# Expert merge: two sums in two successive tiles, ahead of the output bias

### Which function is being tuned?

```python
scores = xf @ gate_w + gate_b
topk_s, topk_i = jax.lax.top_k(scores, TOP_K)          # TOP_K = 2
comb = zeros_like(scores).at[arange(n)[:, None], topk_i].add(topk_s)
h = maximum(einsum('nd,edh->neh', xf, w1) + b1, 0.0)
eo = einsum('neh,ehd->ned', h, w2) + b2
out = einsum('ne,ned->nd', comb, eo)
```

### What was edited?

`merge(b)` is split in two functions. `add_picked(b)` (the sum of the two weighted rows) stands in tile 42 + 2b, `add_own(b)` (the sum with `x5`) in tile 43 + 2b. Both now stand between `add_b1(m+1)` and `add_b2(m)`; the merge stood behind `add_b2(m)`. SyncE's store of the block's output and the load of the `x5` of block b + 4 move one tile later.

```diff
 # SyncE
             for m in range(N + 1):
...
-                for b in merged_after(m - 1) + merged_after(N) * (m == N):
+                for b in merged_after(m - 2):
                     store_out(b)
                     if b + GR < B:
                         load_x5(b + GR)
+            for b in merged_after(N - 1) + merged_after(N):
+                store_out(b)
+                if b + GR < B:
+                    load_x5(b + GR)
 # VectorE
-            def merge(b):
+            def add_picked(b):
                 dve.wait_ge(weighted, b + 1)
                 if b >= 2:
                     dve.wait_ge(out_stored[b % 2], 16 * (b // 2))
                 v.tensor_tensor(y[b % 2][:, :, :], pick[b % GR][:, :, 0, :], pick[b % GR][:, :, 1, :], ALU.add)\
                     .then_inc(half_sum, 1)
+
+            def add_own(b):
                 dve.wait_ge(half_sum, b + 1)
                 dve.wait_ge(x5_loaded[b % GR], 16 * (b // GR + 1))
                 v.tensor_tensor(y[b % 2][:, :, :], y[b % 2][:, :, :], x5[b % GR][:, :, :], ALU.add).then_inc(summed, 1)
...
                 if m + 1 < N:
                     add_b1(m + 1)
+                for b in merged_after(m - 2):
+                    add_own(b)
+                for b in merged_after(m - 1):
+                    add_picked(b)
                 add_b2(m)
-                for b in merged_after(m - 1):
-                    merge(b)
+            for b in merged_after(N - 2):
+                add_own(b)
             for b in merged_after(N - 1) + merged_after(N):
-                merge(b)
+                add_picked(b)
+                add_own(b)
```

### What did one profiled run look like?

The page is one execution under the profiler, slowest core; times in us unless marked ns, Lnnn a source line. Parts: engine busy times, 40 slices in busy tenths (PEclk is TensorE's granted clock), DMA queues, the critical chain, the costliest instruction groups (busy, mean ns, idle before and its releaser), DMA issues. The chain is left out here.

```text
span 2780.6 us, 49911 instructions
## 1 busy us (share of the span) xinstructions
PE 2399.8 (86%) x16388; PEld 1882.8 (68%) x16388; DVE 1890.5 (68%) x4405; ACT 1516.0 (55%) x3028; POOL 1360.7 (49%) x1313
## 2 busy tenths in 40 slices
PE   5999999579999779999999999877998987799991
PEld 3666667369999645665656656546887776799981
DVE  3888888456566347777777777744777776567773
ACT  3777777445555336676776767753443432223443
POOL 4677777454443164454554545503565554002556
PEclk9999999789999888999999999997999998899996
DMA  2222222152221001111111111114333433446886
GB/s 60 73 74 65 77 63 64 41 167 86 76 60 67 25 18 37 43 41 41 37 44 39 41 41 37 35 33 143 108 122 100 148 119 117 142 140 184 254 252 180
DMA packets 234603, 242.73 MB, mean 87 GB/s; under 512 B 34878, under 2 KB 220480, under 8 KB 234096
## 3 DMA queue, kind: packets, MB, share of 16 engines
q1 hardware_dynamic: 212784, 193.15, 22.8%
q0 software_dynamic: 20480, 46.39, 5.5%
q10 hardware_dynamic: 1088, 0.00, 0.0%
HBM read 133.82 MB, written 101.25 MB: 85 GB/s over the span
## 5 line engine op out<-in xcount | busy, mean ns | idle before, releaser
L1554 DVE TENSOR_REDUCE f_nm<-f_raw 128x4 f32<-128x1024 f32 x256 | 312.8, 1222 | 107.0 <-PE f_raw L1667 104.2
L1390 POOL TENSOR_TENSOR f_hm<-f_hm,f_mhalf 128x64 f32<-128x64 f32 x32 | 366.4, 11450 | 2.7
L1459 ACT ACTIVATE f_PT<-f_sco 128x1024 f32<-128x1024 f32 x256 | 262.2, 1024 | 97.6 <-PE f_sco L1684 97.2
L2393 POOL DMA_INDIRECT d_pick<-expert_out,e_out_slots x128 | 140.3, 1096 | 256.3 <-DMA expert_out<-d_eo 154.2
L916 ACT ACTIVATE b_hT<-b_H,b_b1r 128x512 f32<-128x512 f32 x128 | 88.4, 691 | 162.7 <-PE b_H L1046 146.9
L1684 PE MATMUL f_sco<-f_q4T,f_k4T 64*128 64x256 f32 x1024 | 130.4, 335 | 50.0 <-DMA f_q4T<-f_nmT 35.5
L2412 ACT ACTIVATE d_hh<-d_H 128x512 fp32r<-128x512 f32 x85 | 50.8, 598 | 206.9 <-PE d_H L2498 203.4
L1925 POOL DMA_INDIRECT expert_in<-g_xm,e_slots x128 | 129.9, 1015 | 40.2 <-issue 37.0
L677 PE MATMUL a_bank<-a_w,a_xnT 128*128 128x512 f32 x256 | 128.0, 624 | 21.9 <-ACT a_xnT L394 21.9
L1061 PE MATMUL b_O<-b_w2l,b_hTh 128*128 128x256 f32 x512 | 145.9, 285 | 0.2 <-issue 0.2
L1061 PE MATMUL b_O<-b_w2h,b_hTh 128*128 128x256 f32 x512 | 144.8, 283 | 0.0
(11 more groups left out here) (367 smaller groups left out, 7757.2 us busy)
## 6 DMA issues: line engine op xcount, KB each, us to landing
e_xs<-expert_in SPq DMA_DIRECT2D x85, 256.0 KB
expert_out<-d_eo SPq DMA_DIRECT2D x85, 256.0 KB
x_scratch<-a_x SPq DMA_DIRECT2D x64, 256.0 KB, 2.2
b_w<-in_L_ffn_W_dram SPq DMA_DIRECT2D x16, 1024.0 KB
a_x<-in_x_dram SPq DMA_DIRECT2D x32, 256.0 KB
a_cx<-in_ctx_dram SPq DMA_DIRECT2D x32, 256.0 KB
f_x<-x_scratch SPq DMA_DIRECT2D x32, 256.0 KB
f_q4T<-f_nmT SPq DMA_DIRECT2D x128, 64.0 KB
```

Source lines behind the costliest of these rows:

```text
L1390: g.tensor_tensor(hm[b % 2][:, :], hm[b % 2][:, :], mhalf[:, :], ALU.pow).then_inc(hroot, 1)
L1459: s.activation(PT[n % 3][:, t, :, :], heads(SCO), ACT.Exp, scale=float(DH) ** -0.5).then_inc(probs_ready, 1)
L1554: v.tensor_reduce(nm[:, t, g * HG:(g + 1) * HG], heads(RAW), AX.X, ALU.max, negate=True)\
L2393: g.indirect_dma_start(pick[b % GR][:, t, c, :], None, ex.eo_d[k], bass.IndirectOffsetOnAxis(ap=ex.out_slots[:, b, t, c:c + 1], axis=0), b ...
```

### What were the times without the change?

| | us |
|---|---|
| median of 3 runs (2775.97 to 2776.98) | 2776.13 |
| profiled execution's own time | 2782.32 |
| its span | 2780.6 |
| VectorE busy in the span | 1890.5 (68%) |
| TensorE busy in the span | 2399.8 (86%) |
| first and last start of a merge's first sum | 2550.4 and 2776.5 |
| last start of `add_b2` | 2724.7 |

### Did it help?

The edit hardly moved the run time (-0.47%).

| | before | after |
|---|---|---|
| median of 6 runs (us) | 2777.44 (2775.97 to 2780.38) | 2764.32 (2761.77 to 2769.06) |
| ratio, 95% interval | | 0.9953 [0.9943, 0.9964] |
| profiled execution's span (us) | 2780.6 | 2760.0 |
| start of `add_b2` in tile 0 | 2389.23 | 2384.24 |
| ... in tile 41, the last before a merge | 2545.59 | 2540.49 |

The kernel is 13.1 us faster. The two traces differ by 20.6 us, and three stretches share that. About 5.0 us of it is already there at tile 0, in code that the change doesn't touch. Tiles 0 to 41 add 0.1 us. The tiles with merges give 175.53 - 160.72 = 14.8 us, and the gathers at the end 0.6 us. So the change is to be read from the tiles with merges.

A forecast was written before the change was run, and what follows sets the result against it. The prediction took TensorE to bound the tiles, held up by late `h_low`. 21 merges x 0.65 us gives 13.8 us, and 2776.1 - 13.8 is 2762.3 us; it predicted 2762.5 us, between 2758.5 and 2769 us.

The forecast's parts named there:

- TensorE bounds the tiles: Tiles with merges: TensorE sets their time, busy 153.48 of 167 us, and `down` stood idle 13.1 us for `h_low`.
- nearly all comes back: Tiles following a merge: nearly all of 0.65 us each returns for 21 merges, 13.8 us in all.
- The term per merge: Idle time of `down` waiting for `h_low`: 13.1 us over 20 merges, or 0.65 us a merge.
- one sum fits in VectorE's wait: Ahead of the output bias: one 0.69 us sum fits VectorE's 0.77 us hole, so the bias starts about when it did.
- the later store and load have several tiles in hand: SyncE's output store and `x5` load: moved later, they still have several tiles in hand.
- the end, a row of gathers, only starts earlier: After the last tile: GpSimd's gathers should only start earlier, by the same amount as the tiles gain.
- late gathers might hold up ScalarE: Each second tile: late gathers delay ScalarE's weighting and VectorE's sum, ending about 2785 us; slower by over 0.2%: chance 0.02.

### Why was the prediction right?

The change makes the kernel 13.1 us faster (2777.44 to 2764.32 us, ratio 0.9953 [0.9943, 0.9964]), and the cause is that two sums of VectorE no longer run back to back between the output bias of one tile and the low part of the operand that the next tile's second product waits for. In the trace of before, such a product started 2.88 us after the one before it had ended, where the matmuls in between needed only 2.31; afterwards it starts after about 2.3. The tiles with merges, 42 to 83, got 14.8 us shorter (175.53 to 160.72 us), and a pair of tiles now takes 7.57 us with a merge in it (median; 8.32 before), as without one (7.59).

Point by point:

- That TensorE bounds the tiles and lost its time to those two sums: right. Its idle time with merges fell from 13.5 us of 167 to 0.68 of 142.
- That nearly all comes back, forecast as 21 merges of 0.65 us, 13.8 us, and a time of 2762.5: right, the median is 1.8 us above it. The ratio's interval allows a gain of 10 to 16 us, so that the medians come out this close is in part luck. The term per merge was sized somewhat low, since it took the idle time alone. Behind a merge a tile took 4.58 us, its neighbour 3.74: VectorE's low part came so late that TensorE's first load of weights for the second product started 0.85 us late, and by the profile only part of this is idle time, while the twelve matmuls that had been held up took 1.69 instead of 1.44 us. A pair of tiles went from 8.32 to 7.57 us, or 0.75 us a merge; 21 times that would be 15.8. 14.8 came back, as a few tiles were still longer than their neighbours (tiles 49 and 63 took 4.25 and 4.54 us; why is open).
- That one sum fits in VectorE's wait of 0.77 us ahead of the bias, which is why one sum in each tile replaces two in every second one: true of the changed kernel, but not what decides. With the sums split over two tiles but left behind the bias the stretch was 13.0 us shorter than before (ratio 0.9961). With both sums left in one tile but put ahead of the bias, where they don't fit and delay it, it was 12.7 us shorter (ratio 0.9954). Either half of the change is enough for most of the gain, because each brings the low part close to the time when it is due. It is due about 1.88 us after the end of the last product, 0.14 us ahead of the load of weights at 2.02. In the kernel before it was done at 2.74 behind a merge, with the split alone at 2.02, with the place alone at 1.92, and with both at 1.80 (medians). So there is hardly any slack: with the split alone the tiles took 3.85 us instead of 3.79. In the traces, one of each kernel, the stretch is 1.8 and 2.1 us shorter with both than with either; the medians of the runs don't separate the three.
- That the later store and load have several tiles in hand: right. Moved alone they gave 0.8 us of 175.5 in the trace, and a ratio of 0.9985 [0.9970, 1.0001].
- That the end, a row of gathers, only starts earlier: right, it took 55.94 us before and 55.30 after.
- That late gathers might hold up ScalarE, and through it every second tile: this exists but is rare. In the kernel with both sums ahead of the bias one gather out of 21 blocks came 2.7 us late and cost one tile about 1.5 us. In the changed kernel ScalarE's wait for gathers was 4.0 us from 2558 to 2697 us, against 4.5 before, though the DMA engines were 0.90 busy instead of 0.81. And with the later store and load alone that wait fell from 6.3 to 1.4 us over the tiles with merges, while the tiles took as long as before: it doesn't set their time.

The trace of the changed kernel is 20.6 us shorter than that of before, more than the runs show. 5.0 us of that was there at the first tile, ahead of anything that the change touches.

### What carries over to other kernels?

Where an engine in program order serves the bottleneck, ask of each instruction how late the next one that the bottleneck waits for may be. Work placed right behind a result that nobody waits for soon, and right ahead of one that is due, costs its length minus that slack; here one sum cost 0.06 us a tile and two cost 0.85. Moving it one line up, or halving it, each gave most of the gain: compare with the slack before building both. For an operand of a matmul the due time is the first load of weights of its group, here 0.29 us earlier than the group's start in the chain (2.02 and 2.31 us after the last product), and a chain without a gap can still hide a late operand: look at the loads' start times. When two traces are compared, anchor them at the last event that the change can't reach, and compare waits over the same stretch.

### What did the runs show of the hardware?

GpSimd's gather took longer when it started while a VectorE sum of two tiles in SBUF was running. In the kernel with the split sums behind the bias (GpSimd's timeline, then VectorE's):

```profile
2614.17 1.52 POOL L2397 DMA_INDIRECT d_pick<-expert_out,e_out_slots  x1 [1.63 <-PE d_O L2529]
2615.99 0.99 POOL L2397 DMA_INDIRECT d_pick<-expert_out,e_out_slots  x1 [0.30 <-issue]
```

```profile
2614.13 0.68 DVE L2480 TENSOR_TENSOR d_y<-d_y,d_x 128x512 f32<-128x512 f32 x1
2614.73 0.68 DVE L2459 SCALAR_TENSOR_TENSOR d_hl<-d_H,d_hh 128x512 fp32r<-128x512 f32 x1
```

From 2541 to 2700 us 32 of the 40 gathers that overlapped a sum in their first microsecond took about 1.5 us, and the 42 others 1.0; in the kernel before it was 17 of 19, against none of 57. The end of `down` (a tile's second product) releases every second gather, and the output bias ahead of the sum, when the sum stands behind the bias; ahead of it they hardly meet (2 gathers of 84 in the changed kernel), and there no gather of this stretch took over 1.01 us. Here GpSimd had time to spare, so the 0.52 us cost nothing that the runs show.

The Trainium skill, in "SBUF — State Buffer", section "SBUF: two separate sides", says that VectorE and GpSimd share a pair of ports to SBUF, that a VectorE operation with two inputs in SBUF takes it against a GpSimd operation that reads SBUF, and that whoever starts first holds it for the whole instruction while the other blocks. The traces agree that the two collide, and that in 32 of the 40 overlaps the sum, 0.03 to 0.04 us earlier, is the one that wins; but the gather became 0.52 us longer where 0.64 us of the sum were left. In 7 others, with the sum 0.035 us earlier too, the gather took its 1.0 us and the sum 0.76 us instead of 0.68, so there the traces differ from the page; in one, with the sum 0.34 us earlier, the gather took 1.21 us.

A group of twelve matmuls whose operand came late by 0.85 us took 1.69 us in the chain instead of 1.44, and one whose operand came late by 0.13 us took 1.55. In both the first matmul of the group took 0.38 us instead of 0.28, and the load of its weights started 0.14 us after VectorE had finished the operand.

The time at which the first tile's output bias starts varied by 8.6 us (2384.24 to 2392.83 us) over the five traces, with the same code ahead of it: of the order of the gain, which is why parts of a change worth 1 or 2 us are read here from the trace and not from the medians.
